# Token attention of a transformer kernel: the projections of query, key and value as five bf16 passes over split weights and samples

## The chip, the cores and the metric

The kernel runs on one core of one Trainium2 chip, as a single launch. The metric is device microseconds from launch to end (lower is better); a version is judged by the median of several runs. The profile shows one execution of the program, instruction by instruction.

## The reference, cut to what matters

The whole computation is a chain of five blocks over 16 samples of 512 tokens with 192 channels: token attention that pools 512 tokens to 128, a second attention, a block with attention and a choice of two of eight experts, an attention with ten Sinkhorn rounds, and a quantised two-layer net. The change concerns the first block alone:

```python
def _L0_tok_ref(x, w_qkv, b_qkv, w_proj, b_proj):      # x: (16, 512, 192), 12 heads of 16
    qkv = x @ w_qkv.T + b_qkv                          # 192 -> 3 * 192
    qkv = qkv.reshape(B, tpw, num_windows, 3, HEADS, head_dim)
    ...
    q = q.reshape(B, HEADS, num_windows, Q_STRIDE, WINDOW_SIZE, head_dim).max(axis=3)
    attn = softmax(einsum('bhwqd,bhwkd->bhwqk', q * scale, k), axis=-1)
    o = einsum('bhwqk,bhwkd->bhwqd', attn, v)
    ...
    return o @ w_proj.T + b_proj
```

Everything is float32, and the result is compared at float32's accuracy.

## The kernel before, in words

**Stages.** The program runs its blocks one after the other. Token attention comes first (to about 345 us of the span), then two rounds of ordinary attention over 16 samples each (to 705 us), the choice of experts and its products, the Sinkhorn attention (some 1076 to 1420 us), and the quantised net.

**Token attention.** Each of the 16 samples n is handled in two steps u = 2n and u = 2n + 1, six heads (three groups of 32 rows) in each. The projections of a sample are cut into six pieces, `tk_piece(n, j)`: j = 0 and 2 make the queries of one half of the channels, j = 1 and 3 the keys, j = 4 and 5 the values. A query or key piece is two float32 products of 512 columns (channels 0 to 95 with a row of ones that carries the bias, then channels 96 to 191); a value piece is four of 192 columns. For n > 0 all six write the same PSUM bank, so each piece waits until the one before it is taken out: queries by VectorE (`tk_pool`, a maximum over four tokens), keys by ScalarE (`tk_k_out`), values by VectorE (`tk_take_v`).

**The order on TensorE is written out by hand.** In step u it issues the scores of step u + 1 (`tk_scores`), a piece of the next sample, in even steps the output projection of the sample before (`tk_project`), the turn of the row maxima (`tk_turn_max`), the value products of step u (`tk_pv`), a second piece, the turned scores (`tk_turned_scores`), in odd steps the turn of the output (`tk_turn_o`), and a third piece. The row maximum on VectorE (`tk_row_max`) reads the scores and must end before the turn of the maxima can begin; the piece in between stands beside it. The pieces of sample n are thus spread over the two steps of sample n - 1; those of sample 0 are all made ahead of the loop, and the last two steps have none.

**Loads.** SyncE's queue issues the constants (`tok_w`, `tok_b` and others) in one DMA, a sample in one DMA each (`load_x`, two buffers), and the weights of the first three of five early experts between them. A sample stands in 97 partitions: 96 of channels and one of ones.

**GpSimd** builds masks at the start (`pick`, `ident`, `identb`, `f_pick` and small ones), and during token attention splits the first three experts' weights into a high and a low bf16 part (`split_expert`). All engines wait at their start for all masks (`loaded`). `pick` is first read in the Sinkhorn stage (`t_u_rows`).

Names in the trace: line 736 is a query or key piece, 742 a value piece, 756 the scores, 764 the turn of maxima, 784 the turned scores, 801 the value products, 819 the output projection, 1610 the row maximum. In the second stage 864 is a projection piece, 894 a turn of maxima, 934 a turn of the output. Line 1039 is the experts' first product, which is made of five bf16 passes, and 1064 their second.

Of the kernel before, what the change touches and what calls it, by code (L numbers as in the profile page):

```python
# [17 lines left out]
P = 128  # L18
B = 16
# [93 lines left out]
def build(nc, x, packed, w1, w2, out):  # L113
    with ExitStack() as ctx:
# [111 lines left out]
        tk_x = [tk_take(2 * N_IN, HC + 1).rearrange("p (c n) -> p c n", c=2) for _ in range(2)]  # L226
# [79 lines left out]
        IN_TOK = 3  # L306
        lists_at = XQ_AT + 2 * HIDDEN
# [134 lines left out]
        def loaded(eng):  # L442

            eng.wait_ge(sem("tok_consts_loaded"), 16)
            eng.wait_ge(sem("masks_ready"), 4)
            eng.wait_ge(sem("pick_ready"), 3)
            eng.wait_ge(sem("pads_ready"), 1)
            eng.wait_ge(sem("f_ready"), 10)
# [24 lines left out]
        def _(sp):  # L473
            sp.dma_start(consts[:, 0:TOK_CONSTS], packed[:, 0:TOK_CONSTS]).then_inc(sem("tok_consts_loaded"), 16)

            def load_x(n):
                if n >= 2:
                    sp.wait_ge(sem("tk_piece"), 6 * (n - 1))
                sp.dma_start(tk_x[n % 2][0:HC], x[n]).then_inc(sem(f"tk_x{n % 2}"), 16)

            load_x(0)
            load_x(1)
# [16 lines left out]
            for n in range(2, B):  # L499
                load_x(n)  # L500

            for n, e in enumerate(EARLY):
                if 0 < n < IN_TOK:
                    sp.wait_ge(sem("w_early"), 7 * n)
                    load_expert(e, 2)
                elif n >= IN_TOK:
# [66 lines left out]
        def _(pool):  # L573
            nc.gpsimd.memset(ident[:, :], 0.0).then_inc(sem("mask_zero"), 1)
            nc.gpsimd.memset(identb[:, :], 0.0).then_inc(sem("mask_zero"), 1)
            nc.gpsimd.memset(pick[:, :, :], 0.0).then_inc(sem("mask_zero"), 1)
            nc.gpsimd.memset(ones[:, :], 1.0).then_inc(sem("masks_ready"), 1)
            pool.wait_ge(sem("mask_zero"), 3)
            for k in range(3):
                nc.gpsimd.affine_select(out=pick[:, :, :], in_=pick[:, :, :], compare_op=ALU.not_equal, fill=1.0,  # L580
                                        base=-k, pattern=[[-4, HEADS], [0, P]],
                                        channel_multiplier=1).then_inc(sem("pick_ready"), 1)
                pool.wait_ge(sem("pick_ready"), k + 1)
            for m in (ident, identb):
                nc.gpsimd.affine_select(out=m[:, :], in_=m[:, :], compare_op=ALU.not_equal, fill=1.0, base=0,
                                        pattern=[[-1, P]], channel_multiplier=1).then_inc(sem("masks_ready"), 1)
# [10 lines left out]
            nc.gpsimd.tensor_scalar(f_odd, f_even, -1.0, 1.0, ALU.mult, ALU.add).then_inc(sem("f_ready"), 1)  # L597
            nc.gpsimd.iota(iota8[:, :], pattern=[[1, EXPERTS]], base=0, channel_multiplier=0,
                           allow_small_or_imprecise_dtypes=True).then_inc(sem("masks_ready"), 1)

            nc.gpsimd.memset(zero_row, 0.0).then_inc(sem("m_zero"), 1)
            nc.gpsimd.memset(ones_b, 1.0).then_inc(sem("m_lists"), 1)
# [8 lines left out]
            def split_expert(n, e):  # L611
# [10 lines left out]
                for m in range(0, HT, 2):  # L622
                    nc.gpsimd.tensor_copy(e_down(e)[:, m:m + 2, 0:C], down[:, m:m + 2, :]).then_inc(sem("w_hi"), 1)
                pool.wait_ge(sem("w_hi"), 9 * n + 9)
                pool.wait_ge(sem("w_zeros"), n + 1)
                for half in range(2):
# [4 lines left out]
                                            ALU.subtract).then_inc(sem("w_early"), 1)  # L631
                for m in range(0, HT, 2):
# [3 lines left out]
            pool.wait_ge(sem("m_cleared"), 16)  # L636
            for n, e in enumerate(EARLY):
                split_expert(n, e)
# [79 lines left out]
        def _(pe):  # L718
            loaded(pe)
# [1502 lines left out]
```

## Time and profile before

| what | value |
|---|---|
| median of 3 runs | 1566.53 us (1548.22 to 1566.95) |
| the profiled execution | 1555.71 us |
| its span, first to last instruction | 1553.9 us |
| granted TensorE clock, mean over the span | 0.792 |
| TensorE busy | 1228.5 us (79%) |
| VectorE, ScalarE, GpSimd busy | 778.0, 472.6, 214.3 us |
| share of TensorE in the chain that ended last | 67% |

The busy time of TensorE is a sum over stages with different limits, so the table says nothing yet about what a shorter product is worth in one of them. The granted clock is 1.00 at 2.4 GHz and 0.50 at 1.2 GHz; a mean between them says for what part of the time each was granted.

### The profile page before, as it was taken

To read this page: it belongs to the slowest core of one execution; us is meant where nothing else is said; L and a number is where in the kernel's file an instruction comes from. 1 tells how busy PE (TensorE), PEld (TensorE's weight loads), DVE (VectorE), ACT (ScalarE), POOL (GpSimd) and SP (SyncE) were. 2 spreads that over 40 slices of the span, in tenths; PEclk is the share of its full clock that TensorE was granted. 3 is DMA by queue.
4 is the path that set the end of the run, shared out by engine and by line. 5 is a ranking of instruction groups with operands and counts; after the bars stand their busy time and mean duration, and the time that the engine had idled before them with its cause. 6 is when DMAs were issued, how large, how long until landed. Compare 5 with 4: busy or idle time off the path is not lost.

```text
span 1553.9 us, 42967 instructions
## 1 busy us (share of the span) xinstructions
PE 1228.5 (79%) x18861; PEld 949.6 (61%) x18880; DVE 778.0 (50%) x2068; ACT 472.6 (30%) x1022; POOL 214.3 (14%) x232
## 2 busy tenths in 40 slices
PE   5999999988999999995389991357988888874151
PEld 2566666655777667775357771357888888864121
DVE  2233333333255453425334443544677777755876
ACT  1233333323243333313234440241233333223040
POOL 3200000234100000001700005422212222000000
PEclk8799999987598787956589996675878887855575
DMA  9000000213100000001311112100000000000001
GB/s 323 11 22 22 22 22 22 67 47 92 46 3 2 1 2 2 2 1 49 118 51 50 52 48 62 31 0 3 4 4 4 4 4 3 4 2 0 0 0 40
DMA packets 28790, 48.36 MB, mean 31 GB/s; under 512 B 3632, under 2 KB 21696, under 8 KB 28352
## 3 DMA queue, kind: packets, MB, share of 16 engines
q1 hardware_dynamic: 25536, 39.33, 8.2%
q0 software_dynamic: 3072, 6.30, 1.3%
q8 instruction: 152, 2.49, 0.7%
q14 instruction: 30, 0.25, 0.1%
HBM read 33.20 MB, written 12.41 MB: 29 GB/s over the span
## 4 chain that ended last, share of the span: by engine, by line
PE 67%; DVE 20%; POOL 5%; ACT 4%; issue 3%; DMA 1%; ACTq 0%; POOLq 0%; DVEq 0%
PE ps L1162 9%; PE ps L736 8%; PE ps L864 5%; PE ps L1039 4%; PE ps L1064 4%; PE ps L801 3%; PE ps L742 3%; PE ps L926 3%; PE ps L889 3%; PE ps L756 2%; POOL rows_dram L648 2%; PE ps L911 2%; PE ps L784 2%; POOL big L656 2%; PE ps L1210 2%
## 5 line engine op out<-in xcount | busy, mean ns | idle before, releaser
L1162 PE MATMUL ps<-big 128*128 128x32 bf16 x7680 | 217.2, 181 | 34.2 <-DVE big L1957 19.7
L1162 PEld LDWEIGHTS ps<-big 128*128 128x128 bf16 x7680 | 208.0, 99 | 45.1 <-DVE big L1957 22.9
L736 PE MATMUL ps<-big,consts 97*96 97x512 f32 (+1 forms) x256 | 134.1, 651 | 13.7 <-DVE consts L1584 13.7
L1945 DVE TENSOR_REDUCE big<-ps 128x24 f32<-128x48 f32 x160 | 32.7, 205 | 107.2 <-PE ps L1162 106.6
L1702 DVE TENSOR_REDUCE big<-ps 128x12 bf16<-128x1536 f32 x32 | 56.2, 1758 | 58.8 <-PE ps L889 58.8
L1415 ACT ACTIVATE big<-ps 128x512 f32<-128x512 f32 x96 | 50.4, 597 | 103.6 <-PE ps L911 103.6
L736 PEld LDWEIGHTS ps<-big,consts 97*96 97x96 f32 (+1 forms) x256 | 39.2, 172 | 68.0 <-issue 60.5
L1536 ACT ACTIVATE big<-big 128x128 f32<-128x128 f32 x192 | 56.9, 387 | 72.0 <-DVE big L1986 72.0
L864 PE MATMUL ps<-big,consts 96*96 96x512 f32 (+1 forms) x128 | 77.8, 743 | 0.4 <-ACT big L1392 0.3
L1600 DVE TENSOR_REDUCE big<-ps 96x128 f32<-96x512 f32 x32 | 22.0, 687 | 103.4 <-PE ps L736 102.3
L1358 ACT ACTIVATE big<-ps 128x512 f32<-128x512 f32 x96 | 50.4, 597 | 73.1 <-PE ps L784 73.1
L1039 PE MATMUL ps<-big 128*128 x371 | 66.6, 326 | 1.9 <-DVE big L1874 0.9
L1610 DVE TENSOR_REDUCE big<-ps 128x6 bf16<-128x1536 f32 x32 | 56.2, 1757 | 21.2 <-PE ps L756 21.2
L1471 ACT ACTIVATE big<-ps 128x512 f32<-128x512 f32 x78 | 34.2, 488 | 105.5 <-PE ps L1039 105.5
L1064 PE MATMUL ps<-big 128*128 x468 | 63.7, 286 | 1.4 <-DVE big L1881 1.4
L926 PEld LDWEIGHTS ps<-big 128*64 128x64 f32 x1536 | 60.1, 167 | 7.6 <-issue 7.1
L926 PE MATMUL ps<-big 128*64 128x17 f32 x1536 | 63.3, 231 | 0.0
L1888 DVE TENSOR_REDUCE big<-ps 128x192 f32<-128x384 f32 x39 | 21.8, 558 | 79.7 <-PE ps L1064 79.7
L1519 ACT ACTIVATE big<-ps,neg_reg 128x1536 f32<-128x1536 f32 x16 | 24.6, 1535 | 116.8 <-PE ps L1147 116.8
L911 PE MATMUL ps<-big 32*128 32x128 f32 x768 | 58.3, 351 | 0.0
L668 POOL TENSOR_SCALAR_AFFINE_SELECT big<-big 128x1536 f32<-128x1536 f32 x16 | 24.8, 1550 | 237.3 <-ACT big L1519 237.3
L656 POOL DMA_INDIRECT big<-results_dram,consts x32 | 30.3, 948 | 174.5 <-DMA results_dram<-big 165.0
(360 smaller groups left out, 2381.9 us busy)
## 6 DMA issues: line engine op xcount, KB each, us to landing
big<-x_dram SPq DMA_DIRECT2D x16, 384.0 KB, 3.3
consts<-packed_dram SPq DMA_DIRECT2D x1, 4459.0 KB, 17.5
rows_dram<-big SPq DMA_DIRECT2D x1, 3744.0 KB, 17.9
big<-rows_dram SPq DMA_DIRECT2D x39, 96.0 KB, 2.0
results_dram<-big SPq DMA_DIRECT2D x39, 96.0 KB, 1.6
big<-w_dram SPq DMA_DIRECT2D x12, 288.0 KB, 3.8
big<-w_dram SPq DMA_DIRECT2D x16, 192.0 KB, 3.8
big<-w_dram SPq DMA_DIRECT2D x4, 576.0 KB, 5.9
```

What stands on the lines that cost most here:

```text
L656: nc.gpsimd.indirect_dma_start(out=taken[j], out_offset=None, in_=ys, in_offset=bass.IndirectOffsetOnAxis(ap=place_i[:, j % 2, j // 2:j // ...
L736: last = nc.tensor.matmul(o[0:HC, :], w[tk_rows(c), c, at:at + HC], xT[tk_rows(c), c, :], start=(c == 0), stop=(c == 1))
L864: last = nc.tensor.matmul(f_qk_bank(g), w[rows, c, part * C + co * HC:part * C + (co + 1) * HC], f_xT[block % 2][rows, c, :], start=(c == ...
L911: last = nc.tensor.matmul(ps[1][:, r, cols], k, q, start=False, stop=True, skip_group_check=True)
L926: last = nc.tensor.matmul(ps[1][w * WQ:(w + 1) * WQ, 3, h * (HD + 1):(h + 1) * (HD + 1)], f_pT[u % 2][:, at:at + WQ], f_ve[u % 8][:, h, :] ...
L1039: last = nc.tensor.matmul(m_hidden(half), side, e_at(expert, k * HIDDEN + cols.start, cols.stop - cols.start), start=(k == 0), stop=(k == ...
L1064: last = nc.tensor.matmul(o[:, 0:n], part[i % 2][:, cols], e_at(expert, at, n), start=(m == 0 and part is e_hi), stop=(m == HT - 1), skip_ ...
L1162: last = nc.tensor.matmul(sums_wide(g, k), kernel_part(i, part)[:, at:at + P], x, start=(part == 0), stop=(part == 1), skip_group_check=True)
L1358: nc.scalar.activation(f_pT[u % 2][:, r * TB:(r + 1) * TB], ps[1][:, r, :], ACT.Exp, scale=SCALE).then_inc(sem("tk_p"), 1)
L1536: last = nc.scalar.activation(block, block, ACT.Exp, scale=l1_sv[:, at:at + 1])
L1610: nc.vector.tensor_reduce(f_mx[u % 2].rearrange("p (r n) -> p r n", r=GROUPS)[:, :, 0:2], ps[0][:, 0:3, :].rearrange("p r (a k) -> p r a k ...
L1702: nc.vector.tensor_reduce(f_mx[u % 2].rearrange("p (r n) -> p r n", r=GROUPS)[:, :, 0:4], ps[0][:, 0:3, :].rearrange("p b n -> p (b n)").r ...
```

## The change: five bf16 passes instead of float32 products

Each weight w and sample x is split into a bf16 high part (a cast) and a bf16 low part (the rest, cast). A float32 product is then three kinds of product: high by high, low by high, high by low. The 192 channels stand as a first chunk of 128 rows and a second of 64. Two of the products of the second chunk are laid one under the other in one pass (the second chunk of x stands twice in its 128 rows, once beside the high and once beside the low weights), and the low part of x in its second chunk shares a pass with the rows that carry the bias. That makes five passes, `TK_CHUNKS`, for a query or key piece, and five for each of the two column groups of a value piece.

- SyncE loads the token weights and each sample folded into 128 rows, six DMAs each (`load_folded`), instead of one. A sample's buffer is now free when the low part of the sample two before it is made, not when its pieces are.
- GpSimd splits each sample from 1 on (`tk_split`: two casts, two subtractions). ScalarE and VectorE split sample 0 and the weights at the start. The split of the experts is cut into three parts, put behind the splits of samples 3 to 5, 8 to 10 and 13 to 15, and the loads of the second and third expert move behind those of samples 7 and 12.
- The mask `pick` is built after the split of sample 1, no longer ahead of everything; the first reader waits for it itself. TensorE's wait for all masks comes behind the pieces of sample 0.
- The order of TensorE's work in the loop, with the value products behind the turn of maxima, is the same in both kernels.

```diff
+        tk_x = [big[:, 2 * N_IN * k:2 * N_IN * (k + 1)].rearrange("p (c n) -> p c n", c=2) for k in range(2)]
+        tk_xp = [big[:, 2 * N_IN * (2 + k):2 * N_IN * (3 + k)].bitcast(BF16).rearrange("p (c n) -> p c n", c=4)
+                 for k in range(2)]
...
+        TK_CHUNKS = ((0, 0, P), (2, 1, P), (1, 0, P), (0, 2, P), (3, 3, HC + 1))
...
+        TK_EXPERT_LOADS = (7, 12)
+        TK_EXPERT_SPLITS = (3, 8, 13)
...
-            sp.dma_start(consts[:, 0:TOK_CONSTS], packed[:, 0:TOK_CONSTS]).then_inc(sem("tok_consts_loaded"), 16)
+            def load_folded(to, src, done):
+
+                sp.dma_start(to[0:64, 0, :], src[0:64, 0, :]).then_inc(sem(done), 16)
+                sp.dma_start(to[64:P, 0, :], src[0:64, 1, :]).then_inc(sem(done), 16)
+                for at in (0, 64):
+                    sp.dma_start(to[at:at + 32, 1, :], src[64:HC, 0, :]).then_inc(sem(done), 16)
+                    sp.dma_start(to[at + 32:at + 64, 1, :], src[64:HC, 1, :]).then_inc(sem(done), 16)
 
             def load_x(n):
                 if n >= 2:
-                    sp.wait_ge(sem("tk_piece"), 6 * (n - 1))
-                sp.dma_start(tk_x[n % 2][0:HC], x[n]).then_inc(sem(f"tk_x{n % 2}"), 16)
-
+                    sp.wait_ge(*((sem("tk_lo"), 2 * (n - 2)) if n > 2 else (sem("tk_first_lo"), 2)))
+                load_folded(tk_x[n % 2], x[n], f"tk_x{n % 2}")
+
+            tok_b = OFFSET["tok_b"][0]
+            load_folded(tk_w, packed[0:HC, 0:tok_b].rearrange("p (c n) -> p c n", c=2), "tk_w_loaded")
             load_x(0)
+            sp.dma_start(consts[:, tok_b:TOK_CONSTS], packed[:, tok_b:TOK_CONSTS]).then_inc(
+                sem("tok_consts_loaded"), 16)
             load_x(1)
...
+            def tk_split(n):
+
+                src, to = tk_x[n % 2], tk_xp[n % 2]
+                pool.wait_ge(sem(f"tk_x{n % 2}"), 96 * (n // 2 + 1))
+                if n >= 2:
+                    pool.wait_ge(sem("tk_piece"), 6 * (n - 1))
+                for c in range(2):
+                    nc.gpsimd.tensor_copy(to[:, c, :], src[:, c, :]).then_inc(sem("tk_hi"), 1)
+                pool.wait_ge(sem("tk_hi"), 2 * n)
+                nc.gpsimd.tensor_tensor(to[:, 2, :], src[:, 0, :], to[:, 0, :], ALU.subtract).then_inc(sem("tk_lo"), 1)
+                nc.gpsimd.tensor_tensor(to[0:64, 3, :], src[0:64, 1, :], to[0:64, 1, :],
+                                        ALU.subtract).then_inc(sem("tk_lo"), 1)
+
+            pool.wait_ge(sem("tk_ready"), 1)
+            tk_split(1)
...
+            for n in range(2, B):
+                tk_split(n)
+                for k, first in enumerate(TK_EXPERT_SPLITS):
+                    if n == first:
+                        expert_hi(k, EARLY[k])
+                    if n == first + 1:
+                        expert_lo(k, EARLY[k])
+                    if n == first + 2:
+                        expert_down_lo(k, EARLY[k])
...
                 if j == 0:
-                    pe.wait_ge(sem(f"tk_x{n % 2}"), 16 * (n // 2 + 1))
+                    pe.wait_ge(*((sem("tk_lo"), 2 * n) if n > 0 else (sem("tk_first_lo"), 2)))
...
                 if j < 4:
                     at = j % 2 * C + j // 2 * HC
-                    for c in range(2):
-                        last = nc.tensor.matmul(o[0:HC, :], w[tk_rows(c), c, at:at + HC], xT[tk_rows(c), c, :],
-                                                start=(c == 0), stop=(c == 1))
+                    for k, (wc, xc, rows) in enumerate(TK_CHUNKS):
+                        last = nc.tensor.matmul(o[0:HC, :], tk_wp[0:rows, wc, at:at + HC], xT[0:rows, xc, :],
+                                                start=(k == 0), stop=(k == len(TK_CHUNKS) - 1))
                 else:
                     for t in range(2):
                         at = (2 * (j - 4) + t) * P
-                        for c in range(2):
-                            last = nc.tensor.matmul(o[:, t * C:(t + 1) * C], xT[tk_rows(c), c, at:at + P],
-                                                    w[tk_rows(c), c, 2 * C:3 * C], start=(c == 0), stop=(c == 1))
+                        for k, (wc, xc, rows) in enumerate(TK_CHUNKS):
+                            last = nc.tensor.matmul(o[:, t * C:(t + 1) * C], xT[0:rows, xc, at:at + P],
+                                                    tk_wp[0:rows, wc, 2 * C:3 * C],
+                                                    start=(k == 0), stop=(k == len(TK_CHUNKS) - 1))
...
+            pe.wait_ge(sem("tk_w"), 3)
             for j in range(6):
                 tk_piece(0, j)
+            loaded(pe)
+            pe.wait_ge(sem("tk_ready"), 3)
...
+            act.wait_ge(sem("tk_x0"), 96)
+            nc.scalar.activation(tk_xp[0][:, 0, :], tk_x[0][:, 0, :], ACT.Copy).then_inc(sem("tk_first_hi"), 1)
+            nc.scalar.activation(tk_xp[0][:, 1, :], tk_x[0][:, 1, :], ACT.Copy).then_inc(sem("tk_first_hi"), 1)
+            act.wait_ge(sem("tk_w_loaded"), 96)
+            act.wait_ge(sem("tk_ready"), 1)
+            nc.scalar.activation(tk_wp[:, 2, :], tk_w[:, 1, :], ACT.Copy).then_inc(sem("tk_w_hi"), 1)
+            nc.scalar.activation(tk_wp[0:64, 3, :], tk_w[0:64, 1, :], ACT.Copy)
+            act.wait_ge(sem("tok_consts_loaded"), 16)
+            for row in (64, 96):
+                last = nc.scalar.activation(tk_wp[row:row + 1, 3, :], const("tok_b")[row:row + 1, :], ACT.Copy)
+            last.then_inc(sem("tk_w_hi"), 1)
...
+            dve.wait_ge(sem("tk_w_loaded"), 96)
+            nc.vector.tensor_copy(tk_wp[:, 0, :], tk_w[:, 0, :]).then_inc(sem("tk_w_hi"), 1)
+            dve.wait_ge(sem("tk_first_hi"), 2)
+            nc.vector.tensor_tensor(tk_xp[0][:, 2, :], tk_x[0][:, 0, :], tk_xp[0][:, 0, :],
+                                    ALU.subtract).then_inc(sem("tk_first_lo"), 1)
+            nc.vector.tensor_tensor(tk_xp[0][0:64, 3, :], tk_x[0][0:64, 1, :], tk_xp[0][0:64, 1, :],
+                                    ALU.subtract).then_inc(sem("tk_first_lo"), 1)
+            dve.wait_ge(sem("tk_w_hi"), 3)
+            nc.vector.tensor_tensor(tk_wp[:, 1, :], tk_w[:, 0, :], tk_wp[:, 0, :], ALU.subtract).then_inc(
+                sem("tk_w"), 1)
+            nc.vector.tensor_tensor(tk_wp[64:P, 2, :], tk_w[64:P, 1, :], tk_wp[64:P, 2, :],
+                                    ALU.subtract).then_inc(sem("tk_w"), 1)
+            nc.vector.tensor_tensor(tk_wp[96:97, 3, :], const("tok_b")[96:97, :], tk_wp[96:97, 3, :],
+                                    ALU.subtract).then_inc(sem("tk_w"), 1)
```

## Rows read from the trace of the kernel before

**Rows 1.** Busy time in stretches; columns: us, busy by engine (instructions), clock, DMA, GB/s

```profile
82.30:101.60 19.30, 19.29 (x251) 12.23 (x246) 7.28 (x10) 6.68 (x15) 0.00 (x0) 1.00 0.09 24
304.00:323.30 19.30, 19.29 (x248) 12.24 (x246) 7.28 (x10) 6.75 (x16) 10.09 (x16) 1.00 0.33 94
```

**Rows 2.** Chain that ended last, one sample of token attention; columns: start us, us, what

```profile
159.26 1.89 PE ps L736 x4
...
169.41 1.89 PE ps L736 x4
...
173.08 1.50 PE ps L742 x8
...
176.15 1.31 PE ps L742 x8
```

**Rows 3.** The same chain over the stage, the first piece of a sample

```profile
34.48 3.66 PE ps L736 x4
...
63.12 1.89 PE ps L736 x4
...
313.10 1.89 PE ps L736 x4
```

**Rows 4.** Timeline: row maxima and turns; start, us, engine, operation, [idle before, releaser]

```profile
161.65 0.22 PE L764 MATMUL ps<-identb,big 128*96 128x128 bf16 x1
...
169.50 1.76 DVE L1610 TENSOR_REDUCE big<-ps 128x6 bf16<-128x1536 f32 x1 [0.40 <-PE ps L756]
...
171.31 0.26 PE L764 MATMUL ps<-identb,big 128*96 128x128 bf16 x1
```

**Rows 5.** Timeline of TensorE in the experts' products, which are bf16 passes

```profile
852.59 1.79 PE L1039 MATMUL ps<-big 128*128 x10
...
854.87 1.63 PE L1064 MATMUL ps<-big 128*128 x12
```

**Rows 6.** GpSimd's instructions by form, 0 to 345 us: busy us, mean ns

```profile
L621 POOL CAST big<-big 128x384 bf16<-128x384 f32 x18 | 8.3, 510 | 0.0
...
L628 POOL TENSOR_TENSOR big<-big 128x384 bf16<-128x384 f32 x6 | 5.5, 910 | 0.2
```

**Rows 7.** Timeline in the Sinkhorn stage: a VectorE operation beside one of GpSimd

```profile
1172.32 6.16 POOL L674 TENSOR_TENSOR big<-big 128x1536 bf16<-128x1536 f32 x2
...
1172.43 3.02 DVE L1973 TENSOR_TENSOR big<-big 128x24 f32<-128x24 f32 x1
```

**Rows 8.** Timeline of TensorE: waits ahead of a turn, second stage

```profile
531.04 0.42 PE L934 MATMUL ps<-ident,big 128*96 128x128 f32 x2 [0.69 <-DVE big L1709]
...
575.21 0.66 PE L934 MATMUL ps<-ident,big 128*96 128x128 f32 x2 [1.22 <-DVE big L1709]
...
653.01 0.26 PE L894 MATMUL ps<-identb,big 128*96 128x128 bf16 x1 [1.02 <-DVE big L1702]
```

**Rows 9.** Busy time in stretches, columns as in rows 1: sample 1, second stage

```profile
34.50:63.10 28.60, 28.60 (x241) 15.49 (x241) 6.59 (x8) 6.79 (x15) 10.93 (x17) 0.62 0.08 21
425.00:652.90 227.90, 215.76 (x2987) 164.83 (x2987) 116.15 (x326) 86.38 (x191) 0.00 (x0) 0.87 0.01 2
...
653.10:707.00 53.90, 45.33 (x505) 37.77 (x506) 20.27 (x70) 10.74 (x26) 2.09 (x3) 0.50 0.01 1
```

**Rows 10.** Timeline of the start

```profile
1.25 0.87 SPq L479 DMA_DIRECT2D big<-x_dram  x2
...
12.07 1.37 DVE L1584 COPY consts<-consts 1x576 f32<-1x576 f32 x2 [9.14 <-POOL iota L598]
...
13.70 9.49 PE L736 MATMUL ps<-big,consts 97*96 97x512 f32 x16 [13.70 <-DVE consts L1584]
...
18.22 1.28 ACT L1341 ACT_TABLE_LOAD   x1 [18.22 <-DVE big L1600]
...
20.30 0.57 ACT L1347 ACTIVATE big<-ps 96x512 f32<-96x512 f32 x1
```

**Rows 11.** DMA issues by line: count, KB each, median us to landing

```profile
big<-x_dram SPq DMA_DIRECT2D x16, 384.0 KB, 3.3
```

More of the change, by code:

```diff
@@ L573, in _ @@
         def _(pool):
[L574 to L586, printed above, removed]
             nc.gpsimd.memset(f_pick, 0.0).then_inc(sem("f_ready"), 1)
@@ L597, in _ @@
             nc.gpsimd.tensor_scalar(f_odd, f_even, -1.0, 1.0, ALU.mult, ALU.add).then_inc(sem("f_ready"), 1)
+            nc.gpsimd.memset(ident[:, :], 0.0).then_inc(sem("mask_zero"), 1)
+            nc.gpsimd.memset(identb[:, :], 0.0).then_inc(sem("mask_zero"), 1)
+            nc.gpsimd.memset(ones[:, :], 1.0).then_inc(sem("masks_ready"), 1)
+            pool.wait_ge(sem("mask_zero"), 2)
+            for m in (ident, identb):
+                nc.gpsimd.affine_select(out=m[:, :], in_=m[:, :], compare_op=ALU.not_equal, fill=1.0, base=0,
+                                        pattern=[[-1, P]], channel_multiplier=1).then_inc(sem("masks_ready"), 1)
             nc.gpsimd.iota(iota8[:, :], pattern=[[1, EXPERTS]], base=0, channel_multiplier=0,
@@ L601, in _ @@
             nc.gpsimd.memset(zero_row, 0.0).then_inc(sem("m_zero"), 1)
+            def tk_split(n):
[11 more added lines that the diff above has]
+            tk_split(1)
+            nc.gpsimd.memset(pick[:, :, :], 0.0).then_inc(sem("mask_zero"), 1)
+            pool.wait_ge(sem("mask_zero"), 3)
+            for k in range(3):
+                nc.gpsimd.affine_select(out=pick[:, :, :], in_=pick[:, :, :], compare_op=ALU.not_equal, fill=1.0,
+                                        base=-k, pattern=[[-4, HEADS], [0, P]],
+                                        channel_multiplier=1).then_inc(sem("pick_ready"), 1)
+                pool.wait_ge(sem("pick_ready"), k + 1)
             nc.gpsimd.memset(ones_b, 1.0).then_inc(sem("m_lists"), 1)
@@ L623, in split_expert, with expert_lo @@
                     nc.gpsimd.tensor_copy(e_down(e)[:, m:m + 2, 0:C], down[:, m:m + 2, :]).then_inc(sem("w_hi"), 1)
+            def expert_lo(n, e):
+                parts, down = w_stage[2 if n < IN_TOK else 0]
                 pool.wait_ge(sem("w_hi"), 9 * n + 9)
@@ L631, in split_expert, with expert_down_lo @@
                                             ALU.subtract).then_inc(sem("w_early"), 1)
+            def expert_down_lo(n, e):
+                parts, down = w_stage[2 if n < IN_TOK else 0]
                 for m in range(0, HT, 2):
@@ L718, in _ @@
         def _(pe):
-            loaded(pe)
             def tk_rows(c):
@@ L1576, in _ @@
             for k in range(2):
+                nc.vector.memset(tk_xp[k][64:P, 3, :], 1.0)
+            nc.vector.memset(tk_wp[64:P, 3, :], 0.0).then_inc(sem("tk_ready"), 1)
+            for k in range(2):
                 nc.vector.memset(f_mx[k], 0.0)
[L1578 to L1580 removed]
+                nc.vector.memset(tk_ve[k][:, :, :, HD:HD + 1].rearrange("p t h o -> p (t h) o"), 1.0)
             nc.vector.memset(f_onT[HC:HC + 1, 0, :], 1.0).then_inc(sem("tk_ready"), 1)
+            dve.wait_ge(sem("tk_w_loaded"), 96)
[12 more added lines that the diff above has]
+                                    ALU.subtract).then_inc(sem("tk_w"), 1)
+            nc.vector.tensor_copy(f_weights("tok_pw")[HC:HC + 1, 0, :], const("tok_pb")[HC:HC + 1, :]).then_inc(
+                sem("tk_ready"), 1)
             loaded(dve)
[L1583 to L1585 removed]
             chain = [0]
```

33 lines of the change are left out of this document (16 added, 17 removed).

## The prediction

> **What bounds the kernel now.** I read the chain of waits first: two thirds of it are TensorE, and the line second in it is token attention's query and key product. So the question is whether that stage is bound by TensorE alone. The busy times by stretch answer it: one sample there lasts 19.3 us, of which TensorE is busy 19.29, at a granted clock of 1.00, while VectorE is busy 7.28 and ScalarE 6.68 [rows 1]. The chain through one sample [rows 2] is made of TensorE's lines only; four query and key pieces take 1.89 us each and two value pieces 1.50 and 1.31. The samples repeat: the first piece of sample 2 stands at 63.12 us, that of sample 15 at 313.10, so a period is (313.10 - 63.12) / 13 = 19.23 us [rows 3], and 14 samples (2 to 15) are made at that pace. Sample 1 took 63.12 - 34.48 = 28.64 us, because in its stretch the granted clock was 0.62 on average, that is 1.2 GHz for three quarters of it [rows 9]. What this stage saves on TensorE is therefore time of the kernel, until another wait comes up; the row maxima are the candidate.
>
> **The change, part by part.**
>
> **The passes.** The nearest rows for a bf16 pass are the experts' products at full clock: ten passes, five of 512 and five of 256 columns, in 1.79 us, and twelve, six of 384 and six of 192, in 1.63 [rows 5]. Five passes of 512 are 2560 of 3840 columns: 1.19 us. Ten of 192 are 1920 of 3456 columns: 0.91 us. A query or key piece loses 1.89 - 1.19 = 0.70 us, a value piece 1.40 - 0.91 = 0.50. Per sample TensorE loses 4 x 0.70 + 2 x 0.50 = 3.80 us of work.
>
> The page "TensorE: Matmul & The Clock Gate" of the Trainium skill (Back-to-back issue gap) gives 131 ns as the sustained time of a 512-column matmul in a stream with weight loads. The rows give 1.79 x 512 / 3840 = 239 ns at most, so the measurement is kept; by the page's 131 ns a piece would shrink by another half microsecond, which is a rival below.
>
> **The wait that takes its place.** Between the end of the scores and the turn of the maxima lie 1.90 us in the odd step: scores end at 169.41 [rows 2], VectorE's row maximum runs from 169.50 for 1.76, and the turn starts at 171.31 [rows 4]. The piece between them takes 1.89, so it fits exactly. Shortened by 0.70, it leaves a wait of 0.70: this piece gains nothing. In the even step the turn comes at 161.65 [rows 4], 2.39 after the scores' end at 159.26 [rows 2], since the output projection also stands there; 0.49 of the 0.70 is gained, 0.21 becomes a wait. Behind the waiting turn stand the value products, the next piece and the turned scores, so the wait is paid in full. The other pieces do not precede a turn of maxima. They share one PSUM bank, and each waits for the taking out of the one before, but that has cover which the change does not shorten: the value products or the turned scores stand between them. They gain in full: 0.70 + 0.70 + 0.50 + 0.50.
>
> Per sample: 0.49 + 2 x 0.70 + 0 + 2 x 0.50 = 2.89 us, period 19.23 - 2.89 = 16.34. Over 14 samples that is 40.5 us. The ends: 3.80 per sample if neither wait came (53 us), 1.89 if the value pieces also ran into the bank's emptying (26 us).
>
> **GpSimd's split.** Casts of 384 columns take 0.51 us, subtractions 0.91 [rows 6]; for 512 columns 0.68 and 1.21, so a sample costs 2 x 0.68 + 2 x 1.21 = 3.8 us of 16.34. The expert parts are added to nine of the samples; the largest, ten instructions of the high part, adds some 5 us. Its cover is wide: a sample's split may begin when the pieces of the sample two before are made and must be done two steps later. If it were late, TensorE would wait with everything behind it. In the stretch where GpSimd already worked 10.09 us, VectorE's sum stayed 7.28 and the sample 19.3 [rows 1], so I add nothing there.
>
> **At the start** there is a lock to be seen: in the Sinkhorn stage a VectorE subtraction of 24 columns, both inputs in SBUF, lasted 3.02 us while a GpSimd subtraction ran [rows 7]. The new start has five VectorE subtractions of that kind, and GpSimd's split of sample 1 falls near them; each can be held by one GpSimd instruction, 1.21 us. The page "SBUF — State Buffer" of the Trainium skill (SBUF: two separate sides) calls this an exclusive lock between GpSimd and a VectorE operation with two SBUF inputs; [rows 7] agree with it, and by it the row maxima, which read PSUM, are spared, as in [rows 1].
>
> **The start itself.** Now the first product is at 13.70, behind the copy of the bias rows and that behind GpSimd's masks [rows 10]. After: twelve DMAs ahead (0.43 us of issue each [rows 10], from 0.80 to about 6.0), the last landing some 3.3 later [rows 11], at 9.3; ScalarE's table load 1.28 and six copies at about 0.57 [rows 10], to 14.0; three VectorE subtractions at 0.68 (half of the 1.37 of the two row copies [rows 10]), to 16.1; first product near 16.4, 2.7 later than now. The ends are 14.5, if the landing takes a microsecond less and the copies overlap, and 20, if each subtraction meets the lock. Against this, the four pieces of sample 0, now 9.49 us [rows 10], shorten by 2.8 (0.70 each) to 3.5 (in proportion), and the value pieces by 1.0. I take the sum of the start as -1, between -4 and +3.
>
> **Sample 1.** Its 28.64 us become 16.34 if the clock is up, or about 28.8 if it is down throughout: 6.9 us of the old 28.64 at full clock did 6.9 / 19.23 of a sample, so the other 21.7 did the rest at a rate 1.76 times slower, and 16.34 x 1.76 = 28.8. Whether denser but shorter pieces bring the clock back sooner no row shows; I take the middle, 22.5, a gain of 6.
>
> **What costs nothing.** SyncE issues six DMAs a sample instead of one, 2.6 us beside 16.34; behind a waiting load on its queue stand only the next loads. The mask `pick` moves behind GpSimd's split of sample 1; behind it on GpSimd are small masks and the wait for the clearing DMA, and its reader comes 1000 us later. The third expert's split ends with sample 15's, ahead of its reader in the second stage. The last two steps have no pieces and stay.
>
> **Sum** against the profiled execution: -40.5 - 6 - 1 = -47.5, from 1555.71 to 1508. The median of the runs is 10.8 us above that execution and the lowest run 7.5 below; I add 4 for the difference and forecast 1512.
>
> **The rivals.**
>
> *The new wait brings the clock down (slower, if it lasts).* Place: the 0.70 us ahead of the turn of maxima in each odd step. In the second stage a wait of 1.22 us ended with the clock down (the pair of turns behind it took 0.66 instead of 0.42), and one of 1.02, ahead of a turn of maxima and value products as here, at 653.01, from where the clock was 0.50 for 54 us; after one of 0.69 it stayed up [rows 8, 9]. A wait of 0.70 is like the one that did no harm, the place like one that did. Price: at 1.2 GHz a sample takes 28.8 us instead of 16.34. It decides from the point where (1 - p) / 16.34 + p / 28.8 = 1 / 19.23, p = 0.35 of the stage. In that stage the mean from 425 to 653 us was 0.87 [rows 9], so p = 0.26: then 18.4 us a sample, 11.5 us gained in all 14, about 1543. At p = 0.6 it is 22.1 us a sample and about 1600. Chance 0.12, a third of it slower than no change.
>
> *The bank's emptying takes over.* If the value pieces meet it, 1.89 a sample: 1555.7 - 26 - 4, plus 4, 1530. For it: all pieces share one bank. Against: the cover named above. Chance 0.07.
>
> *The split is late.* If GpSimd's instructions took twice the rows' time, the nine samples with expert parts would last 18 us instead of 16.34: 15 us lost, 1527. Against: [rows 1] show no mutual slowing. Chance 0.04.
>
> *A pass is cheaper than the rows say.* If a pass took half of what [rows 5] give, 0.60 a piece, only the pieces of `j` 1 and 2 would gain from it: 2 x 0.60 x 14 = 17 us, 1495. The page on TensorE named above speaks for it, [rows 5] against it. Chance 0.03.
>
> **How the numbers follow.** The forecast, 1512, has 0.74, with 1490 to 1530 from the ends of the start and of sample 1 and the spread of the runs. For 8 in 10 the range must reach to the bank and the late split above and towards the cheaper pass below: 1486 to 1543. A measurement of this kernel tells about 2% from no change, that is 31 us, so faster means under 1535: nearly all of the forecast, most of the bank and the split, 0.80 in all; the clock at p near 0.26 and the tails make 0.14 within 2%, and 0.06 slower.
>
> **What would show it.** Right: the period of a sample near 16.3 us at clock 1.00, the turn of maxima waiting about 0.7 us in odd and 0.2 in even steps on VectorE's row maximum, pieces of 1.1 to 1.2 us, GpSimd about 4 us a sample, the first product at 15 to 18 us. Wrong: a clock of 0.50 in stretches between 60 and 300 us, pieces that wait for `tk_lo` (GpSimd) or for the bank, or a stage that follows losing what this one gains.

## The result, and the profile after

| runs, us | before | after | ratio |
|---|---|---|---|
| first comparison, median of 4 and 4 | 1559.54 (1548.22 to 1566.95) | 1483.06 (1471.39 to 1498.78) | 0.9491 [0.9375, 0.9606] |
| second comparison, median of 11 and 6 | 1555.33 | 1496.96 (1476.50 to 1522.56) | 0.9661 [0.9528, 0.9794] |
| all runs, median of 17 and 11 | 1552.5 | 1494.8 | |
| profiled execution, span | 1553.9 | 1497.0 | |

The kernel is faster: both intervals end below 0.98. The ratios, with their 95% intervals, are taken over the fast executions of each kernel alone, so they are not the quotients of the medians beside them. (One run of the kernel before, 1673.88 us, stands far from the others and is left out of the last row but one.) The first comparison puts the gain at 76 us and the median at 1483, 3 us below the range; all runs together put it at 57.7, and the two profiles at 56.9. The forecast was 47.5, or 1512 us. So there are two questions: where the 9.4 us come from by which the profiles exceed the forecast, and why four runs could show 19 more. (The two profiled executions happen to spend the same 351.3 us in the second stage, so their difference is free of what that stage adds in other executions.)

**The period.** The timeline of VectorE in the kernel after, its row maximum (line 1692 now, once a step): step 4, ahead of sample 2's work, and 26 steps later.

```profile
59.71 1.76 DVE L1692 TENSOR_REDUCE big<-ps 128x6 bf16<-128x1536 f32 x1 [0.40 <-PE ps L810]
...
272.79 1.76 DVE L1692 TENSOR_REDUCE big<-ps 128x6 bf16<-128x1536 f32 x1 [0.40 <-PE ps L810]
```

Thirteen samples in 213.08 us make 16.39 each, where [rows 3] had 19.23 and the prediction 16.34. The gain is 2.84 a sample, and the chain through one sample, to be read beside [rows 2], shows each part of it (line 789 is a query or key piece, 795 a value piece, 818 the turn of maxima, 873 the output projection):

```profile
189.71 1.10 PE ps L810 x24
190.81 0.02 issue
190.83 1.77 DVE big L1692
192.60 0.04 issue
192.65 0.26 PE ps L818
...
194.41 0.94 PE ps L795 x10
...
196.92 0.83 PE ps L795 x10
...
198.79 1.21 PE ps L789 x5
200.00 0.65 PE ps L873 x4
200.66 0.04 issue
200.69 0.26 PE ps L818
```

A query or key piece takes 1.21 (forecast 1.19), the value pieces 0.94 and 0.83 (0.91). VectorE, which the chain of the kernel before left out in such a sample, is in it once: it ends the wait ahead of the odd step's turn. TensorE's timeline gives that wait:

```profile
190.68 1.28 PE L789 MATMUL ps<-big 128*96 128x512 bf16 x5
192.65 0.26 PE L818 MATMUL ps<-identb,big 128*96 128x128 bf16 x1 [0.69 <-DVE big L1692]
```

It is 0.69 us (forecast 0.70). In the even step the timeline shows no wait, and the chain only 0.04 of issue; yet the turn that comes behind it takes 0.26, where the chain of the kernel before has 0.06 for it at the same place:

```profile
161.16 0.65 PE ps L819 x4
161.81 0.06 PE ps L764
```

So 0.29 stands where 0.06 stood. The 0.21 that were expected are there, but as a turn that no longer overlaps the product ahead of it.

**The clock.** Busy time in stretches of the kernel after, columns as in [rows 1]; the stretches are cut where the granted clock changes:

```profile
24.00:29.00 5.00, 2.27 (x49) 1.66 (x52) 2.09 (x2) 0.27 (x1) 1.44 (x6) 1.00 0.88 303
30.00:32.50 2.50, 2.50 (x22) 0.97 (x11) 1.22 (x1) 1.03 (x3) 0.00 (x0) 0.50 1.11 377
33.50:49.50 16.00, 13.39 (x242) 9.53 (x238) 6.41 (x8) 6.79 (x15) 3.17 (x4) 1.00 0.80 225
50.40:53.00 2.60, 2.60 (x8) 1.91 (x7) 0.69 (x1) 0.00 (x0) 2.52 (x3) 0.50 0.47 143
53.50:288.50 235.00, 222.54 (x3649) 158.89 (x3647) 100.17 (x143) 98.33 (x214) 73.31 (x99) 1.00 0.15 42
289.00:302.00 13.00, 5.06 (x18) 2.73 (x16) 8.50 (x52) 2.14 (x6) 0.00 (x0) 0.50 0.15 43
```

From 53.5 to 288.5 us the clock stands at 2.4 GHz throughout, with the 0.69 us wait in every sample. At the beginning it is at 1.2 GHz only for some 3.5 us around 31 and again around 51. In the kernel before the same view has 27 us of it:

```profile
29.00:56.00 27.00, 26.10 (x175) 12.64 (x175) 5.37 (x5) 6.04 (x13) 10.93 (x17) 0.50 0.29 86
```

Sample 1 took 18.65 us from its first piece to that of sample 2 (31.15 to 49.80), where 28.64 had been and 22.5 were forecast. Of the 18.65, 2.22 are a wait that the next paragraph explains; the 16.43 that are left are close to the 16.34 forecast for a clock that is up.

**SyncE's queue.** The timeline of SyncE's queue, the clearing of `rows_dram`, the first load of the expert's weights, and the first load of sample 2:

```profile
11.38 0.43 SPq L503 DMA_DIRECT2D rows_dram<-big  x1
11.85 21.50 SPq L508 DMA_DIRECT2D big<-w_dram  x1
...
36.58 0.47 SPq L484 DMA_DIRECT2D big<-x_dram  x1
```

One issue held the queue for 21.5 us, and sample 2's six loads are behind it. The last of them was issued at 39.29 and landed 6.8 us later. GpSimd's split of sample 2 waits for these loads and for the end of the clearing transfer, and began at 46.24. The chain shows that the clearing had ended 8.58 us before, so the loads came last:

```profile
11.38 26.28 DMA rows_dram<-big
37.66 8.58 issue
46.24 1.16 POOL big L623 x2
```

TensorE had to wait for the split:

```profile
49.80 2.24 PE L789 MATMUL ps<-big 128*96 128x512 bf16 x5 [2.22 <-POOL big L626]
```

Behind that wait the clock fell once more for those 3.5 us. No step of the prediction had this wait, though a piece that waits for `tk_lo` stood among its signs of being wrong; it came in one sample of 15. The long issue could have been read ahead of the change, since the kernel before has it at the same place:

```profile
12.83 12.88 SPq L490 DMA_DIRECT2D big<-w_dram  x1
```

**The start.** Timeline of VectorE, GpSimd and TensorE; beside [rows 10]:

```profile
0.80 1.28 ACT L1394 ACT_TABLE_LOAD   x1 [0.80 <-PEq L2296]
...
8.75 0.63 ACT L1394 ACTIVATE big<-big 128x512 bf16<-128x512 f32 x1 [6.67 <-DMA big<-x_dram]
...
12.94 0.76 DVE L1659 TENSOR_TENSOR big<-big 128x576 bf16<-128x576 f32 x1 [1.73 <-ACT big L1402]
13.42 1.84 POOL L623 CAST big<-big 128x512 bf16<-128x512 f32 x2 [7.43 <-DMA big<-x_dram]
13.73 1.05 DVE L1661 TENSOR_TENSOR big<-big 64x576 bf16<-64x576 f32 x1
14.81 1.05 DVE L1663 TENSOR_TENSOR big<-consts,big 1x576 bf16<-1x576 f32 x1
...
15.92 6.15 PE L789 MATMUL ps<-big 128*96 128x512 bf16 x20 [15.92 <-DVE big L1663]
```

The first product comes at 15.92 (forecast 16.4), the four pieces of sample 0 take 6.15 instead of 9.49, and the first row maximum stands at 25.67 instead of 27.72. That 15.92 is so near to 16.4 is partly luck: the table load of 1.28, a term of that sum, ran ahead of the first copy and cost nothing, while the three subtractions took 2.92 (12.94 to 15.86) instead of 2.04. What each of the moved pieces of the start is worth was not tested by itself.

### The profile page after: what moved, and what is told of

It is laid out like the page before. It is cut to its first block, busy times and chain, and to the rows that moved or that the text cites. A ratio compares the mean times of both kernels' runs of the same rounds, so it can differ in the third digit from the quotient of the medians.

```text
span 1497.0 us, 43396 instructions
## 1 busy us (share of the span) xinstructions
PE 1155.9 (77%) x18989; PEld 924.2 (62%) x19008; DVE 781.9 (52%) x2074; ACT 479.0 (32%) x1028; POOL 266.1 (18%) x292
## 4 chain that ended last, share of the span: by engine, by line
PE 61%; DVE 23%; POOL 5%; issue 4%; ACT 4%; DMA 2%; SPq 1%; ACTq 0%; DVEq 0%; POOLq 0%
PE ps L1218 10%; PE ps L920 5%; PE ps L1095 4%; PE ps L1120 4%; PE ps L789 3%; PE ps L855 3%; PE ps L982 3%; PE ps L945 3%; POOL rows_dram L702 2%; PE ps L967 2%; PE ps L810 2%; POOL big L710 2%; PE ps L1268 2%; DVE big L1692 2%; DMA rows_dram<-big 2%
## 5 line engine op out<-in xcount | busy, mean ns | idle before, releaser
L789 PE MATMUL ps<-big 128*96 128x512 bf16 (+1 forms) x320 | 84.9, 399 | 18.1 <-DVE big L1663 15.9
L1604 ACT ACTIVATE big<-big 128x128 f32<-128x128 f32 x192 | 56.9, 387 | 71.1 <-DVE big L2068 71.1
L789 PEld LDWEIGHTS ps<-big 128*96 128x96 bf16 (+1 forms) x320 | 35.6, 126 | 52.4 <-DVE big L1663 15.9
## 6 DMA issues: line engine op xcount, KB each, us to landing
consts<-packed_dram SPq DMA_DIRECT2D x1, 4459.0 KB, 16.4
```

What stands on the lines that cost most here:

```text
L789: last = nc.tensor.matmul(o[0:HC, :], tk_wp[0:rows, wc, at:at + HC], xT[0:rows, xc, :], start=(k == 0), stop=(k == len(TK_CHUNKS) - 1))
L1604: last = nc.scalar.activation(block, block, ACT.Exp, scale=l1_sv[:, at:at + 1])
```

## Experiments

Theory: the prediction's account of the steady samples holds, what the profiles show beyond it is the low clock at the beginning, and the rest of the 76 us is a draw of executions whose second stage lasts differently. Rivals: something in the later stages gained as well; TensorE's stream, or the bank, or GpSimd's split, sets the period after all.

### The changed kernel again

No edit; five rounds beside the kernel before.

> The changed kernel once more. Theory A: the change is worth what token attention lost in the two profiles, 54 us, and the rest of the 76 us between the two medians lies in the later stages, where the stretches at 1.2 GHz differ between executions; then more runs bring the difference towards 57 us, and a second profile shows another later-stage time than 1195 us (302 us to the end) at the same 302 us for token attention. Theory B: the later stages themselves became shorter by some 20 us through the change; then the difference stays at 75 us or more, run after run.

Measured: 1496.96 us, ratio 0.9661 [0.9528, 0.9794]; span 1492.9, period 16.39, end of token attention at 297.9 us. The gain of this comparison is 58 us, that of the profiles again. The expectation counts from 302 us; counted from the second stage's first product, as everywhere below, what follows token attention took 1195.0 us here and 1198.2 in the first profile, so this profile alone does not show how far that time can differ.

### Two more profiles of unchanged kernels

> The kernel before, unchanged, for a second profile of it. Theory (the change alone shortens token attention, and the second stage lasts differently from one execution to the next): period 19.23 us and token attention's end at 352 to 354 us, as in the first profile, while the second stage, 351.3 us there, comes out anywhere from 328 to 364. Rival (the second stage's length belongs to the kernel): 351 again within 2 us.

> The changed kernel, unchanged, for a third profile of it. Theory as for the kernel before: period 16.39 us, token attention's end at 297 to 299, what follows the second stage as before within 3 us, and the second stage between 328 and 364 us. Rival: the second stage at 347 to 351 once more, as in the two profiles there are.

Busy time in stretches, kernel before, second profile: the low clock at the beginning, the steady samples, and the second stage.

```profile
31.00:74.00 43.00, 43.00 (x301) 25.08 (x302) 8.86 (x10) 8.37 (x18) 10.93 (x17) 0.50 0.17 48
...
362.30:691.80 329.50, 305.53 (x4000) 231.90 (x4000) 156.55 (x420) 116.69 (x256) 24.00 (x37) 0.82 0.06 18
```

The period is 19.23 again, but the clock stayed at 1.2 GHz for 43 us, not 27, so token attention ended at 362.3 and not 352.7: that end was expected within 2 us and came 8 outside, because it, too, depends on the low clock. The second stage took 329.5 us instead of 351.3, with nearly the busy time of VectorE and ScalarE that the row below has. In the changed kernel's third profile the second stage is

```profile
298.80:650.10 351.30, 328.21 (x4000) 247.34 (x4000) 154.14 (x420) 116.95 (x256) 23.95 (x37) 0.76 0.06 17
```

The kernel before has 351.3 and 329.5, the changed one 351.3, 346.9 and 351.3. For the changed kernel the rival's number came, 351.3 once more. What it says, that the length belongs to the kernel, falls by the kernel before, and by the kernels below that differ in token attention alone: the stage lasts 330 us where its mean clock is 0.82 and 351 where it is 0.76. Nor does the chip decide it: four of the profiles were taken on one chip and have 328.2, 344.7, 346.9 and 363.8 us. The later stages add up to 850.0 and 849.9 us in the two profiles of before and 846.9, 848.0 and 849.8 in those of after. Nothing was gained there beyond 3 us.

### Filling the wait, and filling beside it

Three bf16 passes of 512 columns whose sums are overwritten, ahead of the piece j = 3, which stands in front of the odd step's turn (first kernel, as here), and ahead of j = 1, which stands behind the even step's (second kernel):

```diff
+                    for wc, xc, rows in TK_CHUNKS[0:3] if j in (3,) and n > 0 else ():
+                        nc.tensor.matmul(o[0:HC, :], tk_wp[0:rows, wc, at:at + HC], xT[0:rows, xc, :],
+                                         start=True, stop=True)
                     for k, (wc, xc, rows) in enumerate(TK_CHUNKS):
```

> Three more bf16 passes of 512 columns stand ahead of the piece j = 3, the one that ends ahead of the odd step's turn of maxima; their sums are overwritten by the piece. By the rows of the changed kernel a pass takes 1.21 / 5 = 0.24 us, so the three are 0.73 us, and the turn waits 0.69 us there. Theory (in the odd step VectorE's row maximum, and not TensorE, sets when the turn comes): the wait goes to nearly nothing, the period stays at 16.39 us (at most 16.45), the wait at the turn falls from 0.69 to under 0.05. Rival (TensorE's stream bounds the sample throughout, and the wait is made up elsewhere): period 16.39 + 0.65 to 0.73 = 17.04 to 17.12.

> The same three passes stand ahead of the piece j = 1, behind the even step's value products, where the turn of maxima has already gone by. Theory (this place is TensorE's own): the period grows by the passes' whole time, 0.65 to 0.73 us, to 17.04 to 17.12, and token attention ends 15 times that, some 10 us, later (about 309 us from the span's start where the changed kernel has 298). Rival (the engines that take the pieces out bound the sample): period 16.39, as with the passes at j = 3.

TensorE's timeline with the passes ahead of j = 3, then with those ahead of j = 1, around the odd step's turn:

```profile
188.90 0.85 PE L789 MATMUL ps<-big 128*96 128x512 bf16 x3
189.58 1.24 PE L792 MATMUL ps<-big 128*96 128x512 bf16 x5
190.87 0.26 PE L821 MATMUL ps<-identb,big 128*96 128x128 bf16 x1
```

```profile
198.58 1.28 PE L792 MATMUL ps<-big 128*96 128x512 bf16 x5
200.55 0.26 PE L821 MATMUL ps<-identb,big 128*96 128x128 bf16 x1 [0.69 <-DVE big L1695]
```

At j = 3 the wait is gone and the period 16.39 us: 0.7 us of TensorE's work a sample cost nothing. At j = 1 the wait stays at 0.69 and the period is 17.04 (row maxima at 62.44 and 283.90, 13 samples apart), and token attention ends at 309.7 us. This was the disputed step, and it is shown: the odd step's piece costs the same with five passes and with eight, so making it shorter gains nothing.

### Shorter value pieces

```diff
+                    v_chunks = TK_CHUNKS if n == 0 else TK_CHUNKS[0:3]
                     for t in range(2):
...
-                        for k, (wc, xc, rows) in enumerate(TK_CHUNKS):
+                        for k, (wc, xc, rows) in enumerate(v_chunks):
```

> From sample 1 on a value piece has three of the five passes for each of its two column groups; the products with the low part of the samples, with the second low part of the weights, and the bias are left out of the values. Theory (the value pieces are TensorE's own time, the bank they share is emptied in time): four of ten passes go from each piece, 0.37 us by 0.92 for ten, 0.74 a sample, so the period falls from 16.39 to 15.65. Rival (the bank's emptying has taken over): the period stays at 16.39, and the pieces j = 4 and j = 5 wait for ScalarE's or VectorE's taking out.

The value pieces took 0.60 and 0.49 us in the chain instead of 0.94 and 0.83, 0.68 less, and the period went from 16.39 to 15.72 (row maxima at 74.43 and 263.03, 12 samples apart). Of these 0.68, 0.67 came out: the bank's emptying does not bound the value pieces, even shorter ones. Here alone the clock fell once in the steady samples, for 3 us:

```profile
61.60:64.40 2.80, 2.80 (x33) 2.48 (x31) 0.29 (x1) 0.85 (x2) 0.00 (x0) 0.50 0.00 0
65.00:272.00 207.00, 196.82 (x3200) 136.80 (x3200) 94.34 (x132) 90.12 (x197) 68.89 (x89) 1.00 0.16 45
```

Ahead of this fall stands the wait of 0.69 us in front of the turn, as in every other sample up to 272 us, behind which the clock stayed up. What let it fall this one time the runs do not show.

### More work for GpSimd

```diff
+                for k in range(3 if n > 2 else 0):
+                    nc.gpsimd.tensor_tensor(to[:, 2, :], src[:, 0, :], to[:, 0, :], ALU.subtract).then_inc(
+                        sem("tk_more"), 1)
+                    nc.gpsimd.tensor_tensor(to[0:64, 3, :], src[0:64, 1, :], to[0:64, 1, :],
+                                            ALU.subtract).then_inc(sem("tk_more"), 1)
+                    pool.wait_ge(sem("tk_more"), 6 * (n - 3) + 2 * k + 2)
```

> From sample 3 on GpSimd makes the two subtractions of its split four times over, into the same place: three more pairs at 1.18 + 1.15 us, 7.0 us a sample, on top of some 3.5. Theory (a split may begin when the pieces of the sample two before are made and has one period of cover): period 16.39 us in the samples without expert parts, and in those with them too, since 3.5 + 7.0 + 5 = 15.5 still stays below it; VectorE's and ScalarE's busy time a sample stays 7.1 and 6.9. Rival (the cover is thinner, or GpSimd holds VectorE up): the first piece of a sample waits for GpSimd, period 17 us or more.

Busy time in two stretches of one period, without and with expert parts:

```profile
200.00:216.39 16.39, 15.67 (x256) 11.12 (x255) 7.13 (x10) 6.91 (x17) 10.22 (x10) 1.00 0.13 35
216.39:232.78 16.39, 15.66 (x255) 11.11 (x254) 7.13 (x10) 6.89 (x17) 14.95 (x20) 1.00 0.11 34
```

The changed kernel has 15.67, 7.13, 6.91 and 3.43 in the first of them. GpSimd at 14.95 of 16.39 us moves neither the period nor VectorE. (This execution as a whole took 1523.25 us: its second stage lasted 366.4 us at a mean clock of 0.72.)

### The loads of sample 2 ahead of the large ones

```diff
             load_x(1)
+            load_x(2)
             sp.dma_start(consts[:, TOK_CONSTS:], packed[:, TOK_CONSTS:]).then_inc(sem("consts_loaded"), 16)
...
-            for n in range(2, B):
+            for n in range(3, B):
                 load_x(n)
...
+            tk_split(2)
             pool.wait_ge(sem("m_cleared"), 16)
             for n in range(2, B):
-                tk_split(n)
+                if n > 2:
+                    tk_split(n)
```

> Sample 2 is loaded ahead of the large constants and split ahead of GpSimd's wait for the cleared rows. Theory A (SyncE's queue held that load behind a 21.5 us issue, and sample 2's first piece waited for it): the 2.2 us wait on the split and the half-clock stretch behind it go, token attention ends 3 to 4 us earlier. Rival (the row maxima or the clock take it back): under 1 us.

Measured: 1485.67 us (1476.44 to 1494.53), ratio 0.9642 [0.9536, 0.9748]. GpSimd's split of sample 2 ended at 29.0 us instead of 49.7, and the wait is gone; TensorE's timeline at the first piece of sample 2:

```profile
48.42 1.11 PE L813 MATMUL ps<-big 32*64 32x256 f32 x24
49.46 1.28 PE L792 MATMUL ps<-big 128*96 128x512 bf16 x5
```

The row maximum of step 4 comes at 57.96 instead of 59.71. But in the kernel of the padded j = 3, which loads as the changed one, it comes at 57.94, also without a wait: in both executions the clock had been low for 7 us at the beginning, so that a split that comes late is still in time. (The edit takes two waits of the split away, for the loads and for the clearing; by the chain shown above the loads were the later one.) And the end of token attention is 298.5, since here the clock fell at 284 us, five before it did in the first profile. The change of ratio against the kernel above, 0.9661 to 0.9642, is far inside the intervals. The queue's hold is a cost of 1.5 to 2.2 us of wait in the three profiles of the changed kernel, and its removal can't be told in the time.

### Two thirds of the value products into the wait

```diff
-            def tk_pv(u):
+            def tk_pv(u, groups):
...
-                for r in range(GROUPS):
+                for r in groups:
...
+                early = 2 if u % 2 == 1 or u >= U - 2 else 0
+                if 0 <= u < U and early:
+                    tk_pv(u, range(early))
                 if u + 1 < U:
                     tk_turn_max(u + 1)
                 if 0 <= u < U:
-                    tk_pv(u)
+                    tk_pv(u, range(early, GROUPS))
```

> Two of the three groups of value products (1.0 us) stand ahead of the turn of maxima in odd steps and in the last two. Theory A (the odd step waits 0.69 us for the row maximum with nothing to do): the wait goes, the period of a sample falls from 16.39 to 15.70 us, the kernel by about 10 us. Rival (the chain from the turned scores over the exponentials to the value products binds as well, so that what comes earlier waits there): the period stays at 16.4.

Measured: 1471.25 us (1461.31 to 1516.94), ratio 0.9545 [0.9425, 0.9664], period 15.74, end of token attention at 289.4 us instead of 298.8. The chain around the odd step's turn has no VectorE left:

```profile
201.82 1.21 PE ps L789 x5
203.03 1.04 PE ps L855 x32
204.07 0.19 PE ps L818
204.26 0.58 PE ps L855 x16
```

Of the 0.69 us a sample, 0.65 are gained: work that needs nothing from the row maximum stands in its wait. With the early loads of sample 2 besides:

> Both edits. If they are independent: period 15.70 us and token attention some 13 to 14 us shorter than in the changed kernel, that is 288 us instead of 302 at the start of the second stage; the whole about 0.9% below the changed kernel.

Measured: 1470.19 us (1456.74 to 1513.84), ratio 0.9529 [0.9435, 0.9623], period 15.74, end of token attention at 288.8. That is 10.0 us earlier than in the changed kernel, not the 13 to 14 expected: the early loads added 0.6 to the 9.4 of the moved products. These two are the fastest of the kernels that compute the whole result; which of them is faster the runs don't tell, and as their intervals overlap that of the changed kernel, their gain over it rests on the period. Their profiled executions differ by 37 us, 1468.30 and 1504.89, and the second stage explains nearly all of it:

```profile
289.40:617.60 328.20, 305.06 (x4001) 231.37 (x4001) 155.86 (x420) 116.65 (x256) 24.05 (x37) 0.82 0.06 18
```

```profile
288.80:652.60 363.80, 341.14 (x4000) 255.19 (x4000) 153.34 (x420) 117.39 (x256) 23.97 (x37) 0.73 0.05 16
```

The first is the kernel with only the value products moved, the second that with both edits. The code of the stage is the same in both and in the kernel before; 36 us lie between a mean clock of 0.82 and one of 0.73.

## Why the prediction was right in its mechanism and short in its sum

The profiles differ by 56.9 us, the sum said 47.5. By marks that both traces have (row maxima of steps 0, 2, 30 and 31, the second stage's first product, the end):

| part | forecast | profiles |
|---|---|---|
| start to the first row maximum | -1 | 27.72 to 25.67: -2.1 |
| steps 0 to 2 (first half of sample 1) | -6 for sample 1 | 24.79 to 13.95: -10.8 |
| steps 2 to 30 (14 periods) | -40.5 | 270.82 to 233.17: -37.7 |
| from step 30 to the second stage | 0 | 29.4 to 26.0: -3.4 |
| all that follows | 0 | 1201.2 to 1198.2: -3.0 |

These marks do not cut quite where the prediction's terms do. Between the row maxima of steps 0 and 2 stand three of sample 1's six pieces and what comes ahead of them; behind that of step 30 still stand the two value pieces of sample 15.

**The steady sample** was right in every term but sample 2's: pieces 1.21 and 0.94 or 0.83, wait 0.69, period 16.39 against 16.34, nothing gained by the odd step's piece (the padded kernels), the value pieces in full (the shortened ones), GpSimd's split under cover (the enlarged one). Thirteen periods gave 36.9 us.

**"What costs nothing" was wrong in one sentence**, that behind a waiting load on SyncE's queue "stand only the next loads". The next load was that of sample 2, and it was late: it is the 2.22 us wait and the half-clock stretch behind it, so that steps 2 to 4 took 20.09 us instead of 16.39. (In the third profile the wait was 1.48 us, the clock stayed up behind it, and these steps took 17.70.) The fault was to look for waits on semaphores only; here an issue itself lasted 21.5 us, and 12.88 already in the kernel before.

**Sample 1 is the mis-sized term.** "I take the middle, 22.5" stood between a clock that is up (16.34) and one that is down throughout (28.8); measured are 18.65 in the first profile, so 10.0 us were gained instead of 6. In the three profiles of the changed kernel the first stretch at 1.2 GHz lasted some 3.5 us, in the padded kernels 7 and 14, in the one with more work on GpSimd 17, whose code is nearly the same there, and in the kernel before 27 and 44. So the gain of this term differs with the executions that are compared: from the row maximum of step 0 to that of step 4 the two profiles of the kernel before took 45.6 and 54.0 us, the three of the changed one 34.0, 33.6 and 31.7. Why nearly the same code gets 3.5 us once and 14 another time was not settled.

**The last steps.** Of the 3.4 us behind the row maximum of step 30, 1.04 lie between it and that of step 31 (9.09 to 8.05) and are the value pieces of sample 15, which the forecast counts among its 14 periods. The other 2.3 were not expected, and nothing there was changed: the clock fell at 289 us, 8.2 us after the last row maximum began, in the kernel before at 336, 3.6 after it. In the third profile of the changed kernel it fell at 282, and from the last row maximum to the second stage it took 20.25 us, as in the kernel before, so this is no property of the change.

**The step from the profile to the median failed.** "I add 4 for the difference" rests on three runs of the kernel before, 19 us wide, and had the wrong sign for the four of after. Of the 28.9 us between 1512 and 1483.06, 9.2 are the sum (1508 against the profiled 1498.78), 4 are this addition, and 15.7 lie between the profiled execution, the slowest of the four, and their median. Over all runs the kernel before is 37 us wide (1530.25 to 1566.95, without 1673.88) and the changed one 51 (1471.39 to 1522.56). The second stage alone was 328 to 366 us long in the twelve profiles, whatever the kernel, in step with its mean clock. The median of the first four runs, 1483.06, lies 12 us below the median of all eleven, which is inside the range. The unprofiled runs have no trace, but the mean granted clock of each is known: in the changed kernel it is 0.810 to 0.813 in the three shortest runs (1471 to 1477 us) and 0.777 and 0.782 in the two longest (1523 and 1522), and 0.733 in the run of 1673.88 us of the kernel before. So their time goes with the clock as well; that they lose it in the second stage is an inference. It is also open what sets the clock there; no experiment was made on it.

**The rivals.** The wait of 0.69 us stands in every steady sample of seven profiles; in six of them the clock stayed at 2.4 GHz from 53.5 us to 282 or later, and only with the shortened value pieces did it fall, for 3 us. So it did not do what [rows 8] made possible. The bank and, in the steady samples, the late split were excluded by runs; the split of sample 2 was late by its loads, not by GpSimd's time. A cheaper pass was excluded by the rows: five passes in 1.21 us are 0.24 each, as the experts' rows had it; the Trainium skill's page "TensorE: Matmul & The Clock Gate" (Back-to-back issue gap) states 131 ns for such a stream, and this trace does not show it.

## What to carry to other kernels

When a product is made cheaper, ask of each place where it stands what it covered: here one of six pieces covered VectorE's reduction to the hundredth of a microsecond and gained nothing, until independent products were moved into the wait. Before loads are added to a queue, read how long each issue on it lasts, not only what it waits for. Where the clock of an unrelated stage changes by itself between executions, compare the stage that was changed, by marks that both traces have, before reading anything from the medians.

## What the runs showed of the hardware that was not expected

- A DMA issue on SyncE's queue lasted 21.50 us, right behind the issue of the clearing transfer of 3744 KB; of the other issues of the first 60 us one took 1.33 and the rest 0.41 to 0.61. The issue at this place took 19.5 to 23.1 us in the nine other profiles of the changed kernel and its variants, and 12.88 and 13.24 in the kernel before.
- At the start VectorE and GpSimd held each other up in both directions: subtractions of 576 columns took 1.05 us beside GpSimd's casts and its subtraction, the one just ahead of them 0.76, and the two casts 1.84, where later ones take 1.16. The Trainium skill's page "SBUF — State Buffer" (SBUF: two separate sides) describes an exclusive lock for this pair; these rows agree in that both sides took longer, but do not show whether one waits for the whole instruction of the other. In the steady samples, where VectorE reads PSUM, 14.95 us of GpSimd's work in 16.39 moved nothing.
- The granted clock was at 1.2 GHz while TensorE was busy without a gap: 43.00 us busy of 43.00 in the second profile of the kernel before.
- ScalarE's table load came at 0.80 us, ahead of the wait that its first copy had (8.75), and so cost nothing.
